# Attention sums normalised by way of DMAs in place of TensorE transposes, and the causal mask of the wide score rows added by VectorE

## Chip, cores and metric

One core of one Trainium2 chip. The metric is the device time of one execution in microseconds; the kernel before takes 1620.77 us, the median of 3 runs (1619.95 to 1623.59).

## What is computed

A gated block on x of shape (16, 512, 256), float32. First attention with 16 heads of 16 columns: causal self-attention plus cross-attention to 64 context rows, then an output projection and a gated residual. Then a router picks 2 of 16 experts per row, and a shared path with a short convolution is added. The part that the change touches:

```python
att = jnp.where(causal[None, None], att, -jnp.inf)
y = jnp.einsum('bhqk,bhkd->bhqd', jax.nn.softmax(att, axis=-1), v)
attc = jnp.einsum('bhqd,bhkd->bhqk', qc, kc) * scale
y = y + jnp.einsum('bhqk,bhkd->bhqd', jax.nn.softmax(attc, axis=-1), vc)
y = y.transpose(0, 2, 1, 3).reshape(x.shape[0], T, C)
return y @ Wp + bp
```

## The kernel before

The attention phase goes over the 16 batches in rounds. A round works on three batches at once (`PARTS`): it projects the next one, computes scores, exponentials and value products of the current one, and finishes the one before it (output projection, layer norm, router). Kinds of rounds are "pro", "first", 14 of "mid", "last" and "post". The expert stage and a combining stage follow; they are not touched.

The 256 columns fall into two halves c = 0, 1 of 8 heads (`KC`), each half into two groups g of 4 heads. Of a half, TensorE first computes score rows for the row maxima ("sm" units, `max_unit`, L1384 to L1406). A unit for query tile qt holds (qt+1)*128 keys of n heads: n is 4, 2, 1, 1. For each, a matmul of `ident_b` with `tri` first puts the causal mask into PSUM (L1400), and the products add to it (L1403). VectorE reduces the bank to the maximum (`maxima`, L1199). GpSimd splits the maxima into three bf16 parts (`split_max`, L663), TensorE turns them ("mT"), VectorE copies them, and SyncE carries them by DRAM into the stacked operands (`max_rows`, L465).

Then `main` walks through 24 steps k of each half. Unit (c, k) means step k of half c: a score unit (L1366), the exponential by ScalarE (L869), GpSimd's zeroing of what is not causal (`mask_group`, L684, from L700), and every few steps the value products into `pv_self` and `pv_cross` (L1429, L1412). Beside step k stand other units from tables: maxima of the other half, `PREV_UNITS` for the previous batch (yT, wp, rT, rl, rk), `CUR_UNITS`, `NEXT_UNITS`, and `ROUTE_STEPS` for VectorE. The order on each engine is fixed by these tables; units with a VectorE bank take the 3 banks of `banks_v` in turn.

The value products hold, for each head, 16 rows of unnormalised output and one row of the sum of exponentials, in a strip of 32 partitions. ScalarE copies them to `usum` (L835). TensorE transposes them (`transpose_sums`, L1345: four 128x128 transposes for each of x = cross, s = self, per half and group, 32 per batch). VectorE takes the reciprocal of the sums (L1214) and multiplies (L1216) into `y` and `yc`, and GpSimd adds the two (`add_cross`, L707). At (0,1) and (0,2) of the next round TensorE transposes y (L1463, 8 per batch), VectorE copies yT (L1221), and at (0,4) to (0,7) the output projection runs (`output_projection`, L1472), with VectorE adding into `xr` (L1227).

GpSimd's order in a mid round: `split_max` of (0,1); scatter 0 of the previous batch's rows (L659, an indirect DMA); `add_cross`; scatters 1 and 2; `add_cross`; four additions into `xr` (L729); scatters 3, 4 and 5 (before the fourth, the first four must have landed); `low_parts` of half 0 (L712, 1600 columns); `mask_group` (0,0); `route_rstd` (L625); split and mask of the other group; scatters 6 and 7; `low_parts` of half 1; masks of half 1, with `split_max` between.

SyncE's order: `max_rows`(0,1); `write_parts` of half 0 (L443) and two pairs of `read_stack` (L456, L461: 7 DMAs a pair); `max_rows`(1,0); pairs 2 and 3; `max_rows`(1,1); `write_parts` of half 1; pairs 0 and 1; `max_rows`(0,0) (L469, L471); pairs 2 and 3. A DMA that waits for a semaphore stops those behind it in this order.

## Time and profile before

| what | value |
|---|---|
| median of 3 runs | 1620.77 us |
| profiled execution | 1626.62 us |
| its span in the trace | 1624.9 us |
| TensorE busy (matmuls) | 1499.1 us, 92% |
| VectorE busy | 1187.3 us, 73% |
| ScalarE busy | 855.6 us, 53% |
| GpSimd busy | 890.8 us, 55% |
| DMA, hardware queue of SyncE | 196.35 MB, 42.8% of 16 engines' span |
| maxima on VectorE (L1199) | 832 instructions, 511.7 us, mean 640 ns |
| mask matmuls (L1400) | 704 instructions, mean 249 ns |

Busy time is the union of the instructions' spans. Matmuls are pipelined, so one of 0.27 us can start 0.11 us after the last; how long one holds the engine is read from the distance of two starts. "Idle before" is the time in which an engine stood before an instruction, with the one that released it. The attention rounds end near 1170 us of the span; the two later stages take the rest.

### The profile page before, as it was taken

The numbers are of one execution on the slowest core, as the hardware profiler recorded it, in microseconds if no ns is written. First come the engines' busy times: TensorE is split into PE (matmuls) and PEld (weight loads), VectorE is DVE, ScalarE is ACT, GpSimd is POOL, SyncE is SP. The second block draws the span as 40 slices with busy tenths as digits, with TensorE's granted clock in tenths as the row PEclk, the third lists the DMA queues.
The fourth block names the chain that finished last, engine by engine and source line by source line (L and its number), as shares of the span: only waits on it lengthen the run. The fifth ranks groups of instructions, "written<-read, shape, count | busy, mean of one in ns | idle before, by whom it ended". The sixth has DMA issues, their size and how long they took to land.

```text
span 1624.9 us, 35849 instructions
## 1 busy us (share of the span) xinstructions
PE 1499.1 (92%) x11219; PEld 952.3 (59%) x11219; DVE 1187.3 (73%) x3093; ACT 855.6 (53%) x1823; POOL 890.8 (55%) x1529
## 2 busy tenths in 40 slices
PE   4999999999999999999999999999988988988696
PEld 2556555555655555565555556555447777877474
DVE  5777787877778787777878787788544555654897
ACT  3365665666566566655656665665503232322455
POOL 2244556464655646555564646556544545655573
PEclk8899999999999999999999999999989999999898
DMA  6754544555554455555445555545735764544797
GB/s 169 189 141 123 159 151 142 170 158 146 154 155 151 142 172 148 154 146 163 146 134 176 159 147 142 169 150 160 218 127 159 227 197 145 151 142 139 238 314 231
DMA packets 190613, 268.30 MB, mean 165 GB/s; under 512 B 33048, under 2 KB 136224, under 8 KB 190432
## 3 DMA queue, kind: packets, MB, share of 16 engines
q1 hardware_dynamic: 154208, 196.35, 42.8%
q0 software_dynamic: 12960, 36.51, 6.2%
q10 hardware_dynamic: 23264, 33.19, 6.0%
q8 instruction: 94, 1.54, 0.4%
q14 instruction: 87, 0.71, 0.2%
HBM read 160.28 MB, written 105.66 MB: 164 GB/s over the span
## 4 chain that ended last, share of the span: by engine, by line
PE 71%; DVE 11%; ACT 7%; issue 4%; POOL 3%; DMA 2%; SPq 1%; DVEq 0%; another core or an unknown queue 0%; POOLq 0%; ACTq 0%
PE scalar_bank L1355 10%; PE pv_self L1429 9%; PE scalar_bank L1366 8%; PE vector_bank L1909 7%; PE vector_bank L1403 6%; PE vector_bank L1345 4%; PE vector_bank L1314 4%; PE vector_bank L1400 4%; PE vector_bank L1472 3%; DVE nmax L1199 3%; PE pv_cross L1412 3%; PE vector_bank L1445 2%; PE pv_self L1917 2%; ACT q L808 2%; ACT parts L817 2%
## 5 line engine op out<-in xcount | busy, mean ns | idle before, releaser
L1199 DVE TENSOR_REDUCE nmax<-vector_bank 128x1 f32<-128x384 f32 (+4 forms) x832 | 511.7, 640 | 86.8 <-PE vector_bank L1403 80.7
L869 ACT ACTIVATE pt<-scalar_bank 128x512 f32<-128x512 f32 x640 | 355.3, 599 | 220.4 <-PE scalar_bank L1366 216.0
L700 POOL TENSOR_SCALAR_AFFINE_SELECT pt<-pt 128x256 f32<-128x256 f32 (+1 forms) x640 | 229.6, 375 | 212.3 <-ACT pt L869 204.8
L1366 PE MATMUL scalar_bank<-stack 99*64 99x512 bf16 (+4 forms) x1280 | 282.9, 321 | 1.7 <-ACT ct L869 0.6
L1403 PE MATMUL vector_bank<-stack 96*128 96x128 bf16 (+3 forms) x1024 | 243.6, 301 | 0.0
L1743 POOL DMA_INDIRECT rows<-pt x142 | 139.1, 980 | 124.0 <-DVE pt L1869 81.2
L1400 PE MATMUL vector_bank<-tri,ident_b 128*128 128x128 bf16 (+2 forms) x704 | 175.1, 249 | 15.0 <-DMA stack<-qk_scratch 10.9
L1355 PE MATMUL scalar_bank<-xnT,w_qk 128*128 128x512 f32 x384 | 184.7, 605 | 1.1 <-ACT xnT L794 1.1
L659 POOL DMA_INDIRECT rows<-xn,slot x128 | 132.9, 1039 | 52.9 <-issue 27.9
L1429 PE MATMUL pv_self<-pt,vst 128*32 128x512 f32 (+3 forms) x2048 | 161.1, 438 | 0.1
L1400 PEld LDWEIGHTS vector_bank<-tri,ident_b 128*128 128x128 bf16 x704 | 67.4, 97 | 151.7 <-DVE nmax L1199 79.0
L1909 PE MATMUL vector_bank<-pt 128*128 128x128 f32 x1136 | 150.2, 275 | 1.1 <-DVE pt L1840 1.1
L712 POOL TENSOR_TENSOR parts<-q,parts 128x1600 bf16<-128x1600 f32 x30 | 96.9, 3230 | 95.1 <-ACT parts L824 94.7
L1909 PEld LDWEIGHTS vector_bank<-pt 128*128 128x128 f32 x1136 | 138.2, 192 | 1.6 <-ACT pt L1757 1.3
L1366 PEld LDWEIGHTS scalar_bank<-stack 99*128 99x128 bf16 (+1 forms) x1280 | 102.8, 101 | 59.4 <-ACT pt L869 19.6
L808 ACT ACTIVATE q<-scalar_bank,bias 128x512 f32<-128x512 f32 (+1 forms) x128 | 75.4, 589 | 107.1 <-PE scalar_bank L1355 102.5
L1403 PEld LDWEIGHTS vector_bank<-stack 96*128 96x128 bf16 x1024 | 95.7, 99 | 50.8 <-issue 25.4
L1757 ACT ACTIVATE pt<-scalar_bank 128x256 f32<-128x256 f32 x142 | 54.8, 386 | 102.5 <-PE scalar_bank L1896 78.6
L1429 PEld LDWEIGHTS pv_self<-pt,vst 128*32 128x32 f32 x2048 | 52.4, 109 | 83.0 <-issue 61.4
L1355 PEld LDWEIGHTS scalar_bank<-xnT,w_qk 128*128 128x128 f32 x384 | 68.6, 194 | 52.4 <-issue 50.5
L1862 DVE TENSOR_TENSOR pt<-pt,vector_bank 128x128 f32<-128x128 f32 x142 | 40.2, 283 | 80.0 <-ACT pt L1764 70.6
L1137 DVE TENSOR_TENSOR q<-q,parts 128x512 f32<-128x512 f32 (+1 forms) x128 | 78.2, 612 | 22.4 <-ACT parts L817 18.1
(304 smaller groups left out, 2699.7 us busy)
## 6 DMA issues: line engine op xcount, KB each, us to landing
qk_scratch<-parts SPq DMA_DIRECT2D x31, 1200.0 KB, 4.9
stack<-qk_scratch SPq DMA_DIRECT2D x120, 192.0 KB, 3.0
pt<-rows SPq DMA_DIRECT2D x142, 132.0 KB
stack<-qk_scratch SPq DMA_DIRECT2D x248, 72.0 KB, 2.6
pt<-rows SPq DMA_DIRECT2D x16, 1024.0 KB, 6.1
stack<-qk_scratch SPq DMA_DIRECT2D x124, 128.0 KB, 3.1
stack<-qk_scratch SPq DMA_DIRECT2D x240, 36.0 KB, 2.2
xt<-in_x_dram ACTq DMA_DIRECT2D x15, 512.0 KB
```

Of the source, the lines that this page charges most:

```text
L659: pool.indirect_dma_start(out=rows[:, :], out_offset=bass.IndirectOffsetOnAxis(ap=slot[:, i:i + 1], axis=0), in_=src[:, i % QT, :], in_off ...
L700: pool.affine_select(out=v, in_=v, compare_op=ALU.is_ge, fill=0.0, base=0, pattern=pat, channel_multiplier=-1).then_inc(masked, 1)
L808: act.activation(q32[:, cols], bank(kind, ("proj", c, i))[:, 0:cols.stop - cols.start], ACT.Identity, bias=bias[:, 2 * i + c:2 * i + c + 1 ...
L869: act.activation(dst, bank(kind, ("st", c, k))[:, :], ACT.Exp, scale=SCALE).then_inc(scalar_drained, 1)
L1199: dve.tensor_reduce(dst, src, axis=AX, op=ALU.max, negate=True).then_inc(vector_drained, 1)
L1355: last = pe.matmul(ps[:, :], wq[("q", "cq", "k")[i]][:, k, c, :], xnT[:, k, :], start=(k == 0), stop=(k == KC - 1))
L1366: return pe.matmul(out, stack[c][0:rows, head, key0:key0 + nk], stack[c][0:rows, head, q0:q0 + nq], start=True, stop=True, **kw)
L1400: pe.matmul(ps[:, 0:n * w].rearrange("p (h t) -> p h t", t=w)[:, :, qt * P:w], ident_b[:, :], tri[:, 0:n, :], start=True, stop=False, skip ...
L1403: last = pe.matmul(ps[:, i * w:(i + 1) * w], stack[c][0:STACK, h0 + i, qt * P:(qt + 1) * P], stack[c][0:STACK, h0 + i, K0:K0 + w], start=F ...
L1429: last = pe.matmul(pv_self[32 * j:32 * j + 32, kt * P:T], vst[:, kt, c, HEAD_GROUP * g + j, :], src, start=(kt == KT_ORDER[0]), stop=(kt = ...
L1743: pool.indirect_dma_start(out=self.rows[:, :], out_offset=bass.IndirectOffsetOnAxis(ap=self.xg[r][:, self.C:self.C + 1].bitcast(U32), axis=0),
L1909: last = pe.matmul(psGU[q][:, m * P:(m + 1) * P], self.staged[q][:, c, m, :], self.xT[q][:, c, :], start=(c == 0), stop=(c == KC - 1))
```

## The change

**Sums.** ScalarE stores `usum` of a group to DRAM (`store_sums`, four DMAs a batch, 512 KB each: at (1,0) and (1,9) for half 0, at the end of the round for half 1). SyncE loads the rows of sums as a tile of 128x64 and the rows of outputs as `packed` of 128x1024, with 16 columns of 8 heads on 128 partitions (`read_sums`). VectorE inverts the tile (`invert_sums`: half 0 at (1,15), half 1 in the next round after the first subtraction). SyncE stores the inverses (`write_inverse`) and loads them back, each head's row repeated for its 16 partitions (`read_inverse`). GpSimd multiplies 1024 columns and adds the two halves of 512 (`outputs`), which gives yT in the layout that the projection wants; `wp` is loaded in the matching order of rows, as two DMAs. `transpose_sums`, `normalise`, `add_cross`, `transpose_output` and `output_transposed` are gone.

**Tables.** wp moves from (0,4) to (0,8), the router's steps by 2 to 4 steps later. `outputs` of half 1 stands before the third mask of (0,0), of half 0 at the end of the round.

**Mask.** For query tiles 2 and 3 (n = 1) the mask matmul goes. VectorE adds `tri` (now zero but for its last block) to the PSUM bank and takes the negated maximum in one instruction, which also writes the bank.

```diff
-PREV_UNITS = {(0, 1): ("yT", 0), (0, 2): ("yT", 1), (0, 4): ("wp", 0), (0, 5): ("wp", 1), (0, 6): ("wp", 2), (0, 7): ("wp", 3),
-              (0, 17): ("rT", 0), (0, 18): ("rT", 1), (0, 19): ("rT", 2), (0, 20): ("rT", 3), (0, 22): ("rl",), (1, 12): ("rk",)}
+PREV_UNITS = {(0, 8): ("wp", 0), (0, 9): ("wp", 1), (0, 10): ("wp", 2), (0, 11): ("wp", 3),
+              (0, 20): ("rT", 0), (0, 21): ("rT", 1), (0, 22): ("rT", 2), (0, 23): ("rT", 3), (1, 0): ("rl",), (1, 14): ("rk",)}
+ROUTE_EXP = (1, 3)
+SUMS_INVERTED = (1, 15)
...
+            def read_sums(s, c):
+
+                n = normalised(s, c)
+                for g in range(2):
+                    sp.wait_ge(sums_stored[c][g], 16 * (s + 1))
+                if n > 1:
+                    sp.wait_ge(inverse_stored, 16 * (n - 1))
+                rows = uscr[c].rearrange("g (j r) w (k i) -> g j r w k i", r=32, i=SUM_RUN)[:, :, D, :, :, :]
+                sp.dma_start(sums[:, :], rows.rearrange("g j w k i -> (w k) (g j) i")).then_inc(sums_in, 16)
+                if n > 1:
+                    sp.wait_ge(y_added, YADD.credit + n - 1)
+                rows = uscr[c].rearrange("g (j r) w t -> g j r (w t)", r=32)[:, :, 0:D, :]
+                sp.dma_start(packed[:, :, :].rearrange("p w t -> p (w t)"),
+                             rows.rearrange("g j d x -> d (g j) x")).then_inc(packed_in, 16)
+
+            def write_inverse(s, c):
+
+                n = normalised(s, c)
+                sp.wait_ge(sums_inverted, n)
+                if n > 2:
+                    sp.wait_ge(inverse_in, 16 * (n - 2))
+                sp.dma_start(iscr[c].rearrange("h w (k i) -> (w k) h i", i=SUM_RUN), sums[:, :]).then_inc(inverse_stored, 16)
+
+            def read_inverse(s, c):
+
+                n = normalised(s, c)
+                sp.wait_ge(inverse_stored, 16 * n)
+                if n > 1:
+                    sp.wait_ge(scaled, n - 1)
+                rows = iscr[c].rearrange("h w t -> h (w t)").unsqueeze(0).to_broadcast([D, HU, 2 * T])
+                sp.dma_start(inverse[:, :, :].rearrange("p w t -> p (w t)"), rows).then_inc(inverse_in, 16)
...
+                if prev:
+                    read_sums(b - 1, 1)
+                    write_inverse(b - 1, 1)
+                    read_inverse(b - 1, 1)
                 if cur:
                     max_rows(kind, b, 0, 1)
...
+                if cur:
+                    read_sums(b, 0)
+                if cur and not nxt:
+                    write_inverse(b, 0)
+                    read_inverse(b, 0)
...
                     for pair in range(HU // 2):
                         if pair == 2:
+                            if cur:
+                                read_inverse(b, 0)
                             max_rows(kind, b, 0, 0)
                         read_stack(kind, b, 1, pair)
+                        if pair == 0 and cur:
+                            write_inverse(b, 0)
...
+                    if k == 4 and (c, g) == (0, 0) and PARTS[kind][0]:
+                        outputs(kind, b, 1)
...
+            def outputs(kind, b, c):
+
+                n = normalised(b - 1 if c == 1 else b, c)
+                pool.wait_ge(packed_in, 16 * n)
+                pool.wait_ge(inverse_in, 16 * n)
+                pool.sem_inc(passed, 1)
+                pool.tensor_tensor(packed[:, :, :], packed[:, :, :], inverse[:, :, :], ALU.mult).then_inc(scaled, 1)
+                if c == 0 and PARTS[kind][0]:
+                    pool.wait_ge(vector_filled, VU.upto(kind, b, ("wp", QT - 1)))
+                pool.wait_ge(scaled, n)
+                pool.sem_inc(passed, 1)
+                pool.tensor_tensor(yT[:, c, :], packed[:, 0, :], packed[:, 1, :], ALU.add).then_inc(y_added, 1)
...
                     mask_group(kind, b, 1, 1)
+                    outputs(kind, b, 0)
...
+            def store_sums(kind, b, c, g):
+
+                act.wait_ge(pv_drained, PV.upto(kind, b, ("s", c, g)))
+                if b > 0:
+                    act.wait_ge(sums_in, 16 * normalised(b - 1, c))
+                    act.wait_ge(packed_in, 16 * normalised(b - 1, c))
+                act.dma_start(uscr[c, g], usum_all[:, 2 * g:2 * g + 2, :]).then_inc(sums_stored[c][g], 16)
...
+                    elif n == 1:
+                        w = (qt + 1) * P
+                        late = tri[:, 3 - qt:4, :].rearrange("p a k -> p (a k)")
+                        dve.tensor_tensor_reduce(ps[:, 0:w], ps[:, 0:w], late, -1.0, BIG, ALU.add, ALU.min,
+                                                 nmax[c][:, qt, h:h + 1, 0]).then_inc(vector_drained, 1)
+                        continue
...
+            def invert_sums(s, c):
+                dve.wait_ge(sums_in, 16 * normalised(s, c))
+                dve.reciprocal(sums[:, :], sums[:, :]).then_inc(sums_inverted, 1)
...
             def output_projection(kind, b, t):
                 if t == 0:
-                    pe.wait_ge(vector_drained, VU.upto(kind, b, ("yT", KC - 1)))
+                    pe.wait_ge(y_added, YADD.upto(kind, b, 1))
...
-                if cur:
-                    transpose_sums(kind, b, c, 0, "x")
-                    if c == 1:
-                        pv_cross_products(kind, b, 1, 1)
-                        for kt in KT_ORDER:
-                            pv_self_products(kind, b, 1, 1, kt)
-                    if c == 1 or not nxt:
-                        transpose_sums(kind, b, c, 0, "s")
+                if cur and c == 1:
+                    pv_cross_products(kind, b, 1, 1)
+                    for kt in KT_ORDER:
+                        pv_self_products(kind, b, 1, 1, kt)
```

## Rows read from the trace of the kernel before

**Rows 1.** The page, part 4: the chain of waits, by engine.

```profile
PE 71%; DVE 11%; ACT 7%; issue 4%; POOL 3%; DMA 2%; SPq 1%; DVEq 0%; another core or an unknown queue 0%; POOLq 0%; ACTq 0%
```

**Rows 2.** One stretch: busy us of PE, PEld, DVE, ACT, POOL; clock; DMA share; GB/s.

```profile
510.00:581.00 71.00, 69.28 (x573) 40.65 (x570) 56.95 (x155) 43.92 (x87) 41.53 (x80) 1.00 0.52 155
```

**Rows 3.** Chain in order of time (start, us, what); timeline of TensorE (start, us, what).

```profile
564.43 0.87 PE vector_bank L1472 x4
...
583.79 0.44 PE vector_bank L1345 x4
...
518.07 0.22 PE L1400 MATMUL vector_bank<-tri,ident_b 128*128 128x128 bf16 x1
518.13 0.33 PE L1403 MATMUL vector_bank<-stack 96*128 96x384 bf16 x1
```

**Rows 4.** Timeline of TensorE: units (1,9), (0,8), (1,9).

```profile
531.16 0.38 PE L1366 MATMUL scalar_bank<-stack 99*128 99x512 bf16 x1
...
568.73 0.38 PE L1366 MATMUL scalar_bank<-stack 99*128 99x384 bf16 x2
...
602.14 0.38 PE L1366 MATMUL scalar_bank<-stack 99*128 99x512 bf16 x1
```

**Rows 5.** VectorE's groups by form, 100 to 1200 us: busy, mean ns, idle before.

```profile
L1199 DVE TENSOR_REDUCE nmax<-vector_bank 128x1 f32<-128x512 f32 x238 | 158.3, 680 | 22.6 <-PE vector_bank L1403 22.6
L1216 DVE TENSOR_TENSOR y<-vector_bank,recip_s 128x256 f32<-128x256 f32 x63 | 26.7, 424 | 2.2
L993 DVE TENSOR_TENSOR vst<-vector_bank,bv 128x512 f32<-128x512 f32 x30 | 20.7, 691 | 22.3 <-PE vector_bank L1314 20.0 <-issue 2.3
L1221 DVE COPY yT<-vector_bank 128x512 f32<-128x512 f32 x32 | 20.4, 679 | 1.6 <-PE vector_bank L1463 1.6
L1214 DVE RECIPROCAL recip_s<-vector_bank 128x16 f32<-128x16 f32 x63 | 16.0, 254 | 52.7 <-PE vector_bank L1345 36.0 <-issue 16.6
L1080 DVE MATCH_VALUE_LOAD topi<-top,prob 128x8 f32 x64 | 4.7, 74 | 0.1
```

**Rows 6.** Timeline of GpSimd, last mask to low parts (idle and releaser in brackets).

```profile
542.64 2.08 POOL L700 TENSOR_SCALAR_AFFINE_SELECT pt<-pt 128x128 f32<-128x128 f32 x5
545.79 0.24 POOL L675 CAST mparts<-nmax 128x32 bf16<-128x32 f32 x1 [1.06 <-DVE nmax L1199]
...
553.74 0.72 POOL L707 TENSOR_TENSOR y<-y,yc 128x256 f32<-128x256 f32 x1 [1.37 <-DVE y L1216]
...
563.28 3.23 POOL L712 TENSOR_TENSOR parts<-q,parts 128x1600 bf16<-128x1600 f32 x1
566.46 1.62 POOL L700 TENSOR_SCALAR_AFFINE_SELECT pt<-pt 128x128 f32<-128x128 f32 x5
```

**Rows 7.** Timeline of ScalarE and of SyncE's DMA issues.

```profile
531.58 0.60 ACT L869 ACTIVATE pt<-scalar_bank 128x512 f32<-128x512 f32 x1 [1.23 <-PE scalar_bank L1366]
...
534.83 1.26 SPq L456 DMA_DIRECT2D stack<-qk_scratch  x3
...
538.07 2.63 SPq L456 DMA_DIRECT2D stack<-qk_scratch  x3
540.74 1.83 SPq L461 DMA_DIRECT2D stack<-qk_scratch  x4
...
551.30 2.09 SPq L461 DMA_DIRECT2D stack<-qk_scratch  x4
```

**Rows 8.** DMA issues by kind, 440 to 1007 us: KB, median us to landing.

```profile
stack<-qk_scratch SPq DMA_DIRECT2D x126, 36.0 KB, 2.2
turned_rows<-xT ACTq DMA_DIRECT2D x8, 512.0 KB, 3.8
```

**Rows 9.** End of the attention rounds: timelines, and a stretch with its clock.

```profile
1170.52 1.85 PE L1345 MATMUL vector_bank<-ident,usum 128*128 128x128 f32 x12
...
1185.49 0.25 POOL L625 TENSOR_SCALAR rstd<-mv 128x4 f32<-128x4 f32 x1
...
1190.00:1200.00 10.00, 9.39 (x25) 5.95 (x25) 4.05 (x28) 1.20 (x2) 2.21 (x4) 0.51 0.25 94
```

## What the change will do to the time

> **What bounds the kernel now.** I read the chain of waits first: TensorE holds 71% of it [rows 1]. Then the busy times of one 71 us stretch, the period of one batch: TensorE 69.28 us at a granted clock of 1.00, VectorE 56.95, ScalarE 43.92, GpSimd 41.53, DMA share 0.52 [rows 2]. So a batch is TensorE's program end to end, and the other engines have 14 to 29 us of slack each, as sums. But all run in a fixed order, so what counts is not the sum but whether a value is there when its reader comes. I therefore fix three marks of TensorE in the timeline: unit (1,9) of batch b at 531.16, unit (0,8) of the next round at 568.73, unit (1,9) again at 602.14 [rows 4]: the period is 70.98 us.
>
> **What goes from TensorE.** Four transposes of a 128x512 tile take 0.44 us in the chain, 0.11 each; the mask matmul before a 384-wide product holds TensorE 0.06 us (518.07 to 518.13) [rows 3]. Per batch 32 + 8 transposes and 32 of the 44 mask matmuls go: 40 x 0.11 + 32 x 0.06 = 6.3 us. Were nothing else late, the period would be 64.7 us.
>
> **VectorE.** Removed per batch: 8 reciprocals of 0.25, 8 products of 0.42, 2 copies of 0.68 = 6.7 us. Added: 2 reciprocals of 64 columns, 0.25 to 0.7 each. 32 maxima become two-input instructions on PSUM with a mask in SBUF, written back to PSUM. No row shows that form. From below: no better than the reduction of 512 columns, 0.68, since the copy of as many takes 0.68 too. From above: reduction plus a PSUM-and-SBUF sum done apart, 0.68 + 0.69 = 1.37. I take 0.75, nearest the two-input row of 0.69 [rows 5]; that is +0.07 x 32 = 2.2 us, at most +22. VectorE then stays near 57 - 6.7 + 0.8 + 2.2 = 53 us, with room.
>
> The Trainium skill, "VectorE: DVE Perf Modes", section "Two Vector instructions with no wait between them", says that an operation which also writes out its accumulator is two instructions. By its rule the sum would hold 32 more short ones; at the 0.074 us of the shortest helper instruction here, a value load, 2.4 us per batch, close to what I took. No run here shows it yet.
>
> **The new route of the sums.** Instead of 2 us of transposes and products, each half batch goes: ScalarE copies and stores 512 KB, SyncE loads the 64-column sums and the packed rows, VectorE inverts, SyncE stores the inverses and loads them repeated (512 KB), GpSimd multiplies 1024 columns and adds 512, and then TensorE projects, from (0,8). It ends in a wait that TensorE takes in order: at (0,8) everything behind `wp 0` (scores, maxima, router) stands until `y_added`. I follow half c = 0 of batch b, counted from TensorE's unit (1,9):
> - ScalarE finishes the exponential of (1,9) 1.0 us later (531.58 + 0.60 against 531.16) and issues the store [rows 4, 7]. The store of 512 KB from ScalarE's queue lands in 3.8 us, a 36 KB load in 2.2 [rows 8]. Sums stored at 4.8.
> - SyncE issues two loads at some 0.43 each (3 take 1.26), to 5.7. It then has pair 0 of the stack to issue, 3.2 us (534.83 to 538.07), to 8.9. The sums (4.8 + 0.4 + 2.2 + 0.5 for VectorE) are inverted by 7.9, so the inverse is stored at 8.9 and its landing (11.3) hides under pair 1: 4.5 us here (538.07 to 542.57), 3.2 at best; I take 3.9, to 13.2. The repeated load is issued by 13.6 and, as large as the 3.8 us store, lands at 17.4; with pair 1 at its best, 16.7; I take 16.8 [rows 7, 8].
> - GpSimd has masked the last tile of (1,23) by 13.6 today and about 12.5 then, so it stands until 16.8. From there its own order rules. Between its last mask (544.72) and the end of the low parts (566.51) lie 21.8 us; less the wait of 1.06 for the maxima, less 1.37 for VectorE's y, and less two additions of 0.72, 17.9 us remain, scatters and their landing among them [rows 6]. Added: two `outputs`. From 256 columns in 0.72 and 1600 in 3.23, 1.87 ns a column: 2.15 + 1.20 + 0.3 of waits between = 3.7 each. Two masks lie before the second (0.7). Sum 17.9 + 0.7 + 7.4 = 26.0. `y_added` at 16.8 + 26.0 = 42.8.
>
> TensorE on its own comes to (0,8) much earlier. From (0,8) to the next (1,9) are 33.4 us now [rows 4]; 0.45 of it stands before the wait; the projection moves in (4 x 0.87 = 3.5) and 12 transposes and 16 masks leave (2.3): 34.1. The rest of 64.7 is 30.6, so TensorE would wait 12 us per batch. Loop: 42.8 + 34.1 = **76.9 us, 5.9 more than now**.
>
> The loop does not grow when TensorE has spare time, so the 6.3 us that it saves are gone entirely. A second wait lies inside it: SyncE today issues pairs 2 and 3 until 553.39 (551.30 + 2.09), 22.2 after (1,9) [rows 7]; with four more issues (1.7) and a start 1.1 later the sums of c = 1 are asked for at 25 and in at 27.6, while VectorE comes to `invert_sums` at about 22.5 in its queue, and maxima and subtractions stand behind it. TensorE stands some 4 of its 12 us there. The price is hidden in the other wait; if that one were gone, this one would cost about 4 us alone.
>
> The Trainium skill, "DMA: Bandwidth & Descriptors", section "Anatomy of one DMA", gives about 2.0 us per DMA plus its bytes at 436 GB/s; an estimate from it is 3.2 us for each 512 KB transfer against my 3.8. It speaks against the change, which puts four transfers in line, and by it the loop would be 75.7.
>
> **The ends.** 14 full periods carry the loop: 14 x 5.9 = 83 us. The first batch has no earlier sums: -4. In the last attention round the low parts (3.2) are absent on GpSimd, but so are the projections that gave cover: +6. After the last sums, today 1170.5 to the router's rstd at 1185.49, GpSimd's scatters hide all [rows 9]. The new route after that point: copies 1.3, store 3.8, load 2.6, invert 0.5, store 2.4, load 3.8, GpSimd 3.7, projection and statistics 5.3 = 23.4 against 15.0: +8.4, call it 9. Sum: 83 - 4 + 6 + 9 = **+94 us**. The profiled execution takes 1626.62, so 1721 on its basis; it lies 5.9 above the median of the runs, so **1715 us**.
>
> **Bounds of this forecast.** Low: the inverse is there when GpSimd has masked (12.5 instead of 16.8) and TensorE wins back 0.6: 72.0, so +14 + 11 = 1646; two scatter landings that overlap more would make 1625. High: landings 2.5 us longer under a DMA share that rises (4 MB more per batch) and a lower clock after each wait. In the end stretch, where TensorE has gaps, the granted clock is 0.51, the 1.2 GHz level [rows 9]; if the first work after the wait runs so, I take 1.5 us. That makes 80.9 and 1771; with a dearer maximum on the way, 1790.
>
> **Rivals.**
> - *The route is covered* (chance 0.15). For it: no engine is full but TensorE, and the sums leave a whole half batch ahead. It needs `y_added` at 30.6, not 42.8, thus GpSimd's 26 us must shrink to about 14; its own rows speak against it. Worth 15 x -6.3 + 9 = -86: 1535 us.
> - *The wait eats just what is saved* (0.05): `y_added` near 37, so 71 us per batch, 1620 us. Against it: even without waiting for the inverse it is 38.5.
> - *The two-input maximum is dear* (0.05), at 1.37: +0.69 x 32 = 22 us of VectorE per batch, 73 us busy. It would decide from about 1.2 us an instruction on; 16 of them lie between (0,8) and (1,9), so the loop grows by up to 11 us to 88: about 1870 us.
> - My forecast, *the inverse chain and GpSimd's order set the period* (0.75): slower. The one mechanism decides from 37 us after (1,9) on.
>
> **Numbers.** Differences under 0.2% can't be told from none. Faster 0.15, same 0.05, slower 0.75 + 0.05 = 0.80. The range from 1600 to 1790 leaves out the covered case (0.15) and the dear maximum (0.05); the forecast's own is 1625 to 1790.
>
> **What would show it.** Right: a period of 75 to 81 us; TensorE idle before the first projection at (0,8), ended by GpSimd's addition into yT, 5 to 12 us long; VectorE idle before the reciprocal of 128x64 of c = 1, ended by a DMA; TensorE busy under 64 us per batch. Wrong: no idle time before the projection and a period under 70; then GpSimd's 26 us or the 16.8 for the inverse were too long, and the times at which its addition into yT ends, against unit (1,9), say which. A two-input maximum over 1.0 us would make the third rival right.

## The result, and the profile after

The changed kernel takes 1903.15 us (median, 1893.26 to 1910.19) against 1623.56 us for the kernel before on the same chip: a ratio of 1.1714 with a 95% interval of 1.1686 to 1.1743. The direction was forecast, the size was not: 1715 was said, with 1790 as the upper end. The spans of the profiled executions are 1901.5 and 1624.9 us.

The page of the kernel after: busy times, the granted clock and DMA share in 40 slices, and the chain of waits by engine.

```profile
PE 1490.8 (78%) x10067; PEld 897.2 (47%) x10067; DVE 1146.2 (60%) x3349; ACT 854.0 (45%) x1823; POOL 955.7 (50%) x1529
...
PEclk8898898979797988979797989888796899999898
DMA  7674746566574747475665747465763367445597
...
PE 46%; DMA 13%; DVE 13%; issue 10%; SPq 8%; POOL 6%; ACT 4%; DVEq 0%; POOLq 0%; ACTq 0%; another core or an unknown queue 0%
```

TensorE held 71% of the chain [rows 1] and holds 46% now; DMA landings and SyncE's issues together hold 21%. Five of nine stretches of one batch and the sum of all nine (columns as in rows 2; it answers to that row):

```profile
628.00:638.00 10.00, 9.33 (x84) 4.27 (x86) 8.79 (x41) 6.12 (x12) 3.76 (x12) 1.00 0.78 238
638.00:648.00 10.00, 9.09 (x102) 5.41 (x95) 5.74 (x17) 5.63 (x13) 3.14 (x8) 1.00 0.94 250
648.00:658.00 10.00, 6.63 (x25) 2.97 (x24) 2.37 (x3) 4.47 (x7) 7.71 (x10) 1.00 0.78 209
658.00:668.00 10.00, 6.42 (x23) 2.85 (x24) 6.87 (x21) 5.33 (x12) 7.54 (x10) 0.51 0.64 184
668.00:678.00 10.00, 4.53 (x26) 3.27 (x25) 2.37 (x5) 1.72 (x4) 7.94 (x11) 0.67 0.54 181
...
sum 86.00, PE 68.46 PEld 36.95 DVE 54.10 ACT 43.91 POOL 45.49; mean PE 7.61 PEld 4.11 DVE 6.01 ACT 4.88 POOL 5.05
```

The batch takes 86 us where 71 were needed. In the second stretch the DMA engines are 0.94 busy, in the third to fifth TensorE stands for 12 us, and behind its waits its granted clock is at and near the 1.2 GHz level. The marks of TensorE (answering to rows 4), then what VectorE, GpSimd and SyncE do between them (rows 6, 7):

```profile
627.94 0.38 PE L1411 MATMUL scalar_bank<-stack 99*128 99x512 bf16 x1
661.58 0.50 PE L1449 MATMUL vector_bank<-stack 96*128 96x384 bf16 x1 [6.94 <-DVE nmax L1270]
674.29 2.08 PE L1509 MATMUL vector_bank<-w_p,yT 128*128 128x256 f32 x4 [5.47 <-POOL yT L763]
714.13 0.38 PE L1411 MATMUL scalar_bank<-stack 99*128 99x512 bf16 x1
...
660.42 0.55 DVE L1278 RECIPROCAL sums<-sums 128x64 f32<-128x64 f32 x1 [7.77 <-DMA sums<-sum_scratch]
648.32 2.35 POOL L758 TENSOR_TENSOR packed<-packed,inverse 128x1024 f32<-128x1024 f32 x1 [6.91 <-issue]
685.80 0.23 POOL L672 TENSOR_SCALAR rstd<-mv 128x4 f32<-128x4 f32 x1 [3.86 <-DVE mv L1099]
```

The forecast's two waits of TensorE are there: at the projection (5.47, ended by GpSimd's addition into yT) and behind VectorE's `invert_sums` of half 1 (6.94). The chain of waits through the same stretch (start, us, what; shorter pieces left out) shows what lies ahead of them:

```profile
637.21 5.75 DMA inverse_scratch<-sums
642.98 0.54 SPq L505
643.56 4.77 DMA max_scratch<-mT
648.35 0.77 SPq L472
...
657.58 2.81 DMA sums<-sum_scratch
660.42 0.56 DVE sums L1278
661.00 2.72 DMA inverse_scratch<-sums
663.74 4.27 DMA inverse<-inverse_scratch
...
670.50 2.31 POOL packed L758
...
672.98 1.27 POOL yT L763
```

It runs through SyncE's queue: the store of half 0's inverses lands 5.75 us after its issue, then goes the repeated load, then the store of the row maxima, which lands after 4.77 us, only then pairs 2 and 3, and only then, 29.6 us after unit (1,9), the load of half 1's sums (25 was forecast). Two of these pieces weigh less than they look. While the inverses are on their way SyncE issues pair 1 until 642.05, so it stands for 0.9 us only, and in 10 of 14 rounds not at all. And half 1's inverse is in at 668.01, while GpSimd comes to its product at 670.47 by its own order: in this batch that order ends the loop, as the prediction has it. The store of the maxima is waited out in full. In the kernel before the same store had landed 1.6 us after its issue, in a stretch with about half the DMA share (SyncE's two issues there, and the stretches with their DMA share):

```profile
542.61 0.42 SPq L469 DMA_DIRECT2D max_scratch<-mT  x1
544.20 0.72 SPq L471 DMA_DIRECT2D stack<-max_scratch  x1
...
531.00:541.00 10.00, 9.91 (x89) 5.08 (x88) 8.67 (x30) 5.75 (x11) 4.18 (x13) 1.00 0.70 219
541.00:551.00 10.00, 9.62 (x109) 5.96 (x107) 6.18 (x15) 4.83 (x11) 7.29 (x16) 1.00 0.49 130
```

### The profile page after: what moved, and what is told of

Same layout as the page of the kernel before. It is cut to its first block, busy times and chain, and to the rows that moved or that the text cites. A ratio compares the mean times of both kernels' runs of the same rounds, so it can differ in the third digit from the quotient of the medians.

```text
span 1901.5 us, 34001 instructions
## 1 busy us (share of the span) xinstructions
PE 1490.8 (78%) x10067; PEld 897.2 (47%) x10067; DVE 1146.2 (60%) x3349; ACT 854.0 (45%) x1823; POOL 955.7 (50%) x1529
## 4 chain that ended last, share of the span: by engine, by line
PE 46%; DMA 13%; DVE 13%; issue 10%; SPq 8%; POOL 6%; ACT 4%; DVEq 0%; POOLq 0%; ACTq 0%; another core or an unknown queue 0%
PE vector_bank L1933 6%; PE scalar_bank L1400 6%; PE scalar_bank L1411 5%; PE vector_bank L1509 5%; PE pv_self L1475 4%; PE vector_bank L1449 4%; SPq L462 3%; DMA inverse<-inverse_scratch 3%; DMA max_scratch<-mT 3%; DMA inverse_scratch<-sums 3%; PE vector_bank L1367 2%; SPq L457 2%; DVE nmax L1270 2%; DMA sums<-sum_scratch 2%; POOL packed L758 2%
## 5 line engine op out<-in xcount | busy, mean ns | idle before, releaser
L1449 PE MATMUL vector_bank<-stack 96*128 96x128 bf16 (+3 forms) x1024 | 261.6, 325 | 105.6 <-DVE nmax L1270 103.6
L1263 DVE CUSTOM_DVE_ANT_0 vector_bank<-vector_bank,tri 128x384 f32<-128x384 f32 (+1 forms) x512 | 313.3, 632 | 36.8 <-PE vector_bank L1449 34.2
L1411 PE MATMUL scalar_bank<-stack 99*64 99x512 bf16 (+4 forms) x1280 | 314.0, 357 | 14.2 <-ACT pt L930 10.9
L1270 DVE TENSOR_REDUCE nmax<-vector_bank 128x2 f32<-128x512 f32 (+2 forms) x320 | 214.2, 679 | 113.9 <-PE vector_bank L1449 92.0
L1509 PE MATMUL vector_bank<-w_p,yT 128*128 128x256 f32 x256 | 97.1, 518 | 128.1 <-POOL yT L763 95.1
L1411 PEld LDWEIGHTS scalar_bank<-stack 99*128 99x128 bf16 (+1 forms) x1280 | 110.6, 108 | 117.8 <-ACT pt L930 35.3
L758 POOL TENSOR_TENSOR packed<-packed,inverse 128x1024 f32<-128x1024 f32 x32 | 74.9, 2340 | 129.9 <-issue 88.1
L1509 PEld LDWEIGHTS vector_bank<-w_p,yT 128*128 128x128 f32 x256 | 59.7, 258 | 138.3 <-POOL yT L763 97.2
L1284 DVE TENSOR_TENSOR xr<-vector_bank,xr 128x256 f32<-128x256 f32 x64 | 27.2, 425 | 161.1 <-PE vector_bank L1509 159.9
L879 ACT ACTIVATE parts<-q 128x512 bf16<-128x512 f32 (+1 forms) x128 | 67.4, 527 | 91.8 <-DVE q L1204 91.8
L1278 DVE RECIPROCAL sums<-sums 128x64 f32<-128x64 f32 x32 | 17.7, 552 | 145.3 <-DMA sums<-sum_scratch 138.9
```

Of the source, the lines that this page charges most:

```text
L1263: dve.tensor_tensor_reduce(ps[:, 0:w], ps[:, 0:w], late, -1.0, BIG, ALU.add, ALU.min, nmax[c][:, qt, h:h + 1, 0]).then_inc(vector_drained, 1)
L1270: dve.tensor_reduce(dst, src, axis=AX, op=ALU.max, negate=True).then_inc(vector_drained, 1)
L1411: return pe.matmul(out, stack[c][0:rows, head, key0:key0 + nk], stack[c][0:rows, head, q0:q0 + nq], start=True, stop=True, **kw)
L1449: last = pe.matmul(ps[:, i * w:(i + 1) * w], stack[c][0:STACK, h0 + i, qt * P:(qt + 1) * P], stack[c][0:STACK, h0 + i, K0:K0 + w], start=( ...
L1509: last = pe.matmul(ps[:, 0:C], yT[:, k, t * P:(t + 1) * P], wp[:, k, :], start=(k == 0), stop=(k == KC - 1))
```

## The experiments

All runs in one table. They ran on several chips; each ratio is to the kernel before on the same chip, whose median lay between 1622.55 and 1628.31 us. The period is the mean over 13 rounds (the first of 14 is left out) of the distance between two units (1,9) in TensorE's timeline; the next two columns are its two parts, on either side of the first projection matmul (`wp 0`, which stands at (0,4) in kernels with the old route, at (0,8) or (0,13) in the others). The last column is the way from the last unit (1,9) to the last batch's projection.

| run | median us | ratio to before, 95% | period | (1,9) to wp 0 | wp 0 to (1,9) | last part |
|---|---|---|---|---|---|---|
| before | 1623.56 | 1 | 71.1 | 33.1 | 38.0 | 75.5 |
| after | 1903.15 | 1.169 to 1.174 | 87.5 | 47.3 | 40.2 | 124.7 |
| mask_only | 1632.71 | 1.003 to 1.007 | 71.7 | 33.0 | 38.7 | 74.9 |
| sums_only | 1905.74 | 1.169 to 1.174 | 88.2 | 48.2 | 40.0 | 121.8 |
| gps_order | 1870.56 | 1.148 to 1.154 | 85.1 | 44.7 | 40.3 | 119.1 |
| c1_early | 1925.88 | 1.181 to 1.188 | 88.8 | 49.0 | 39.8 | 125.3 |
| both_moves | 1848.54 | 1.134 to 1.141 | 83.1 | 43.0 | 40.1 | 122.2 |
| late_scatter | 1880.19 | 1.155 to 1.162 | 85.6 | 42.8 | 42.8 | 122.4 |
| free | 1837.02 | 1.126 to 1.135 | 82.4 | 34.7 | 47.7 | 123.2 |
| fill | 1888.13 | 1.155 to 1.169 | 86.5 | 47.8 | 38.8 | 123.5 |
| scatter_last | 1849.73 | 1.138 to 1.145 | 83.3 | 42.5 | 40.8 | 121.9 |
| wp_later | 1777.63 | 1.092 to 1.103 | 79.2 | 44.9 | 34.3 | 115.7 |
| wp_later_ends | 1775.27 | 1.087 to 1.097 | 79.6 | 45.1 | 34.5 | 111.8 |
| after_ends | 1895.88 | 1.163 to 1.171 | 87.4 | 47.3 | 40.1 | 116.0 |
| rows_early | 1811.07 | 1.110 to 1.118 | 80.8 | 46.1 | 34.7 | 119.4 |
| rows_early_fill | 1815.32 | 1.109 to 1.121 | 81.6 | 46.3 | 35.3 | 119.2 |
| traffic | 1739.42 | 1.063 to 1.072 | 78.3 | 33.2 | 45.1 | 86.2 |
| traffic_rows | 1715.87 | 1.051 to 1.059 | 77.3 | 33.2 | 44.1 | 81.4 |
| traffic_spread | 1646.40 | 1.008 to 1.016 | 71.7 | 33.8 | 37.9 | 89.8 |

### The two parts of the change, one at a time

mask_only is the kernel before with VectorE's mask; sums_only is the changed kernel without it:

```diff
-                    elif n == 1:
-                        w = (qt + 1) * P
-                        late = tri[:, 3 - qt:4, :].rearrange("p a k -> p (a k)")
-                        dve.tensor_tensor_reduce(ps[:, 0:w], ps[:, 0:w], late, -1.0, BIG, ALU.add, ALU.min,
-                                                 nmax[c][:, qt, h:h + 1, 0]).then_inc(vector_drained, 1)
-                        continue
```

> The kernel before with the mask part of the change alone: VectorE adds the mask and takes the maximum for query tiles 2 and 3, the 32 mask matmuls per batch go; the sums stay with TensorE's transposes. Theory (the loss comes from the route of the sums alone): TensorE bounds each batch and gets 32 x 0.06 = 1.9 us back, so 1.9 x 15 = 28 us faster than before, near 1595, period near 69. Rival (the two-input maximum is dear): the changed kernel's trace shows one at 0.56 to 0.70 us with 0.14 of accumulator read that overlaps; if it still hurts, by VectorE as the bound, no gain or slower, period 71 or more.

> The changed kernel with the mask matmuls and the plain maxima restored: the route of the sums alone. Theory (a latency loop through the sums): the loop stays; of the restored 1.9 us of TensorE per batch only what lies between the projection wait and unit (1,9), some 1.0 us, lengthens it: 14 to 28 us slower than the changed kernel, near 1920. Rival (VectorE's new maxima and their bank writes carry a part of the loss, by the late maxima splits): faster than the changed kernel by 20 us or more.

The whole loss is the route of the sums: without the mask part the time is the same within the intervals. The 14 to 28 us that the restored mask matmuls were expected to cost in sums_only did not come (1905.74 against 1903.15, and from the projection to (1,9) 40.0 against 40.2). But the mask part is no gain either: alone it costs 0.5% (0.3 to 0.7), and the expected 28 us did not come. Two sums of mask_only's windows, one round of 71.0 us and one of 72.7, and two stretches inside the second:

```profile
sum 71.00, PE 68.37 PEld 38.66 DVE 57.88 ACT 43.98 POOL 41.35; mean PE 4.27 PEld 2.42 DVE 3.62 ACT 2.75 POOL 2.58
...
588.08:592.62 4.54, 4.54 (x34) 3.64 (x33) 3.57 (x12) 1.94 (x4) 1.53 (x5) 0.80 0.62 140
592.62:597.17 4.55, 4.55 (x19) 2.29 (x18) 2.07 (x5) 1.32 (x2) 1.59 (x4) 0.83 0.53 139
...
sum 72.70, PE 70.08 PEld 39.43 DVE 57.93 ACT 43.98 POOL 41.31; mean PE 4.38 PEld 2.46 DVE 3.62 ACT 2.75 POOL 2.58
```

TensorE is busy 0.9 us less than in rows 2 and VectorE 0.9 us more, and the round is as long as before (71.0): what TensorE no longer works it spends waiting. The waits that the profile names grow by 0.5 us per batch, all of them for VectorE's banks (17.3 against 12.9 us over 389 to 1000 us); the rest must lie in shorter gaps, which no view shows. And 5 of 14 rounds are 1.7 us longer, with a granted clock of 0.80 to 0.83 over 9 us; before, 1 of 14 is (72.64). So 71 us was not TensorE's sum alone, and the 64.7 us of the prediction had no ground for at least these 1.9.

### Which wait sets the loop

gps_order moves one step of GpSimd; c1_early moves half 1's DMAs in SyncE's order; both_moves does both.

```diff
 # gps_order
                     last.then_inc(xres_ready, 1)
+                    outputs(kind, b, 0)
...
                     mask_group(kind, b, 1, 1)
-                    outputs(kind, b, 0)
 # c1_early
                             max_rows(kind, b, 0, 0)
+                            if cur:
+                                ask_sums(b, 1)
                         read_stack(kind, b, 1, pair)
...
+                        if pair == 2 and cur:
+                            write_inverse(b, 1)
```

> The changed kernel with one step moved: GpSimd's outputs of half 0 go from the end of the round to after its additions into xr in the next round, so that GpSimd no longer stands 6.9 us for the inverse of half 0. Theory (two chains end at the same addition into yT, GpSimd's order and half 1's own DMA chain, whose inverse lands 5 us after its load issued at 663.74 in the walked batch, at about 668.5, while outputs of half 1 start at 670.47): only about 2 us per batch come back, 20 to 35 us in all, near 1875, and GpSimd then waits for the inverse of half 1. Rival (the inverse of half 0 alone sets the loop): the whole 6.9 us come back, 97 us in all, near 1806.

> The changed kernel with half 1's DMAs earlier in SyncE's order: the load of its sums goes ahead of pair 2 of the stack in its own round (8 us sooner) and the store of its inverses ahead of pair 3. Theory: VectorE's wait of 7.8 us at the reciprocal of half 1 and TensorE's of 6.9 us behind it go, but GpSimd's order still ends at the same time, so TensorE's wait at the projection grows from 5.5 to about 12 us and the period stays within 1 us: total within 15 us of the changed kernel. Rival (the wait on VectorE is a price of its own): 7 us per batch come back, about 100 us in all.

> The changed kernel with both moves together: GpSimd's outputs of half 0 after its additions into xr in the next round, and half 1's sums and inverses earlier in SyncE's order. In the run with GpSimd's move alone (period about 85) GpSimd stands 2.97 us ahead of its low parts for ScalarE, which stands behind TensorE's wait of 5.8 for VectorE; half 1's early DMAs take that wait away. Theory (several chains of like length meet at the addition into yT, each hides the next): 3 us per batch less than with GpSimd's move alone, period 82 to 84, total 1820 to 1850, unless GpSimd's wait for the landing of its fourth scatter, 2.1 us there and 5.1 in the run with the early DMAs alone, grows again and eats it. Rival (each wait has a price of its own): the 5.8 us of VectorE's wait come back whole, period 79, about 1785.

gps_order took the time that was expected: GpSimd's 6.9 us of waiting are gone and 2.4 us per batch come back. But GpSimd's new wait is not for half 1's inverse, as had been expected, but ahead of the low parts, for ScalarE behind TensorE behind VectorE's reciprocal:

```profile
651.61 0.50 PE L1449 MATMUL vector_bank<-stack 96*128 96x384 bf16 x1 [5.80 <-DVE nmax L1270]
655.59 3.22 POOL L768 TENSOR_TENSOR parts<-q,parts 128x1600 bf16<-128x1600 f32 x1 [2.97 <-ACT parts L879]
663.22 2.08 PE L1509 MATMUL vector_bank<-w_p,yT 128*128 128x256 f32 x4 [4.44 <-POOL yT L763]
```

In c1_early VectorE's wait and TensorE's first wait went, as expected, and TensorE's second wait grew by more than the first had been. The whole kernel is 23 us slower, which neither theory had. Its GpSimd and TensorE:

```profile
675.03 0.13 POOL L696 IOTA xn<- 128x4 int32 x1 [5.13 <-DMA rows<-xn,slot]
...
685.32 2.07 PE L1525 MATMUL vector_bank<-w_p,yT 128*128 128x256 f32 x4 [15.92 <-POOL yT L779]
```

GpSimd stands 5.1 us until its first four scatters have landed, where it stood 1.7 in the changed kernel: the fourth, issued at 668.91, now flies beside the packed and the repeated load (issued at 667.08 and 667.73). both_moves fell inside its range; the rival in which each wait has a price of its own (1785) is out.

late_scatter puts scatters 3 to 5 behind the masks of (0,0), scatter_last puts 3 to 7 behind the second maxima split, and free takes TensorE's wait at the projection away (it leaves the attention output out of the result up to the last batch):

```diff
 # late_scatter, on both_moves
-                    for i in range(0, 4) if kind == "post" else range(3, 6):
+                    for i in range(0, 4) if kind == "post" else ():
...
                     mask_group(kind, b, 0, 0)
+                    for i in range(3, 6) if prev else ():
+                        scatter(b - 1, i)
 # free, on late_scatter
-                if t == 0:
+                if t == 0 and kind == "post":
                     pe.wait_ge(y_added, YADD.upto(kind, b, 1))
 # scatter_last, on both_moves, with the first two lines of late_scatter
-                    for i in (6, 7):
+                    for i in range(3, 8):
```

> Both moves, and GpSimd's scatters 3 to 5 go from ahead of the low parts to after the masks of group (0,0), behind the additions into yT. Theory: GpSimd's chain to the addition into yT loses 3 issues of about 1.2 us, a small iota and the wait for the landing of the first four scatters, 6 to 8 us, but half 1's inverse then ends the chain, so 5 to 7 us per batch come back against both moves alone: period 76 to 78, total 1730 to 1770. Rival (the period is set by TensorE's slower work after each wait and by the DMAs, not by GpSimd's order): under 2 us per batch, total within 30 us of both moves.

> The kernel of the run before this one, but in the rounds up to the last attention round TensorE does not wait at the projection: GpSimd's additions write back into packed and the projection multiplies a yT of zeros, so the attention output is left out of the result until the last batch; all instructions and DMAs stay. It measures the period if the new route were covered. The prediction put it at 64.7 us (the period before less 6.3 us of TensorE). Theory after the run of the mask part alone, where 1.9 us of TensorE were exchanged one for one for waits on VectorE's banks: 66 to 69 us. Rival (TensorE's sum sets it): 64.5 to 65.5.

> Both moves, and GpSimd's scatters 3 to 7 together behind the second maxima split (1,1), so that neither the addition into yT nor the split that TensorE waits for at (0,16) (7.8 us in the run without a wait at the projection) has them ahead. Theory (several chains in parallel): from unit (1,9) to the projection half 1's DMA chain still takes 42.7 us, as in both moves (42.9) and with the scatters behind the masks (42.7); only the stretch from the projection to the next (1,9), 40.1 in both moves, gets 1 to 2 us shorter. Period 81 to 82.5, total 1820 to 1845. Rival (GpSimd's order is the one bound): 6 to 8 us per batch come back against both moves, total near 1750.

late_scatter was expected to win 80 to 120 us and lost 32; free, without any wait at the projection, still takes 82.4 us per batch where at most 69 were expected. In late_scatter the win stays out because the way from (1,9) to the projection gets no shorter (42.8 against 43.0), and the loss comes behind the projection, where free loses too. Free's TensorE shows it at the transposes of the maxima at (0,16):

```profile
652.21 0.31 PE L1398 MATMUL vector_bank<-ident_b,mparts 128*96 128x128 bf16 x1 [7.84 <-issue]
```

They need GpSimd's split, and the split had come behind the late scatters (3.8 us per batch in late_scatter). So free does not measure the covered route: it has a new wait of its own, and with scatter_last's order it was not run. With the scatters behind the split (scatter_last) that wait is down to 1.5 us, as in both_moves, and the period is that of both_moves (83.3, 83.1), a little over the 81 to 82.5 that were expected: from (1,9) to the projection it takes 42.5 to 43.0 in all three kernels, whatever GpSimd's order is. In both kernels with late scatters GpSimd stands some 3 us for half 1's inverse, so there the DMA chain sets this length.

### The projection later, and the last round

```diff
 # wp_later, on scatter_last; the router's steps move likewise
-PREV_UNITS = {(0, 8): ("wp", 0), (0, 9): ("wp", 1), (0, 10): ("wp", 2), (0, 11): ("wp", 3),
+PREV_UNITS = {(0, 13): ("wp", 0), (0, 14): ("wp", 1), (0, 15): ("wp", 2), (0, 16): ("wp", 3),
 # after_ends, on the changed kernel, and wp_later_ends, on wp_later
                     experts.load_weights(sp, 0)
+                    read_sums(b, 0)
+                    write_inverse(b, 0)
+                    read_inverse(b, 0)
...
                     experts.load_weights(sp, 1)
```

> The run before this one with the projection and the router's steps five steps later: wp 0 at (0,13) in place of (0,8). Nothing gets faster; TensorE only has five more steps of the batch, 1.34 us each (33.4 us over 25 steps in the kernel before), to do ahead of the wait. Theory (a latency loop whose length is that from (1,9) to the addition into yT, 42.7 us, and from the projection to the next (1,9)): the second part shrinks by 6.7 us to 33, period 75 to 77, total 1735 to 1765. Rival (TensorE, VectorE or the clock set the period by their sums): no change against the run before this one.

> The run before this one, and in the last attention round SyncE asks for the sums and moves the inverses of half 0 ahead of the second block of expert weights, and those of half 1 ahead of the third (the changed kernel has them behind: VectorE waits 17.6 us for the sums of half 0 and 9.7 for those of half 1 there). Theory: the stretch from the last unit (1,9) to the last projection, 119 to 125 us in all runs with the new route so far against 75.5 before, gets 10 to 15 us shorter, and the total with it. Rival (the expert weights are needed as early as they are asked for): what is won there is lost in the expert stage behind, total within 3 us of the run before this one.

> The changed kernel with the same change of SyncE's order in the last attention round and nothing else. Theory: the rounds keep their period of 87.5; only the last stretch gets 10 to 15 us shorter, total 1885 to 1893. Rival: no change.

wp_later brought 72 us and is, with wp_later_ends, the fastest kernel with the whole new route, but its period is 79.2 where at most 77 was expected: TensorE no longer waits at the projection at all, and the next thing is late, the row maxima of (0,1). Here are its wait and, from the chain, the store that it stands behind:

```profile
620.70 1.06 PE L1429 MATMUL scalar_bank<-stack 99*64 99x512 bf16 x4 [3.87 <-DMA stack<-max_scratch]
...
612.01 5.81 DMA max_scratch<-mT
```

The queue is not what delays them: SyncE issues this store 32.3 us after (1,9) (mean of 13 rounds), before the change 33.0. But it lands after 6.1 us in place of 1.9, since two loads of 512 KB, the packed and the repeated one, were issued in the 1.2 us ahead of it. So this wait is a landing that company makes longer.

Both fell short of the expected 10 to 15 us. after_ends shortened the last part by 8.7 us (124.7 to 116.0), the total by 7 with overlapping ranges of the single runs; in wp_later_ends 3.9 us of the last part went and the total can't be told from wp_later. So the expert weights ahead of the sums are one piece of the loss at the end, not most of it.

### The DMAs without anyone waiting for them

What were the last 8 us per batch of wp_later? rows_early lets SyncE do the maxima first; traffic puts all DMAs of the new route into the kernel before, where no engine uses what they bring. SyncE waits for their landings as in the changed kernel, and ScalarE must wait for its stores before it writes `usum` again.

```diff
 # rows_early, on wp_later (ask_packed and read_inverse go behind)
                 if cur:
                     max_rows(kind, b, 0, 1)
+                if prev:
...
 # traffic, on the kernel before; likewise for half 0, and the four stores on ScalarE
+                if prev:
+                    read_sums(b - 1, 1)
+                    write_inverse(b - 1, 1)
+                    read_inverse(b - 1, 1)
                 if cur:
                     max_rows(kind, b, 0, 1)
```

> The run with the projection five steps later, and in SyncE's order the row maxima of (0,1) go ahead of half 1's packed load and repeated load. Theory (the wait moved on to the next DMA in SyncE's order): TensorE's 3.9 us at (0,12) shrink by 2 to 3, since the maxima are stored 1.2 us earlier and not together with two loads of 512 KB; half 1's inverse lands later but has 2.5 us to spare. Period 76 to 78, total 1735 to 1765. Rival (the clock or VectorE sets the period there): within 10 us of the run before.

> The kernel before, untouched in all its arithmetic, with the DMAs of the new route added at the places that they have in the changed kernel (four stores of 512 KB on ScalarE's queue; on SyncE's queue two loads of sums, two packed loads of 512 KB, two small stores and two repeated loads of 512 KB per batch); SyncE waits for their landings in the same order, but no other engine reads what they bring; the repeated load goes into the tile of the packed one. Theory (the loss is latency: engines that wait for these DMAs in order): the DMAs alone cost 0 to 3 us per batch, period 71 to 74, total 1625 to 1670. Rival (the queues and their bandwidth are the bound: longer landings of everything else and SyncE's longer order): 6 us per batch or more, total 1710 or above.

Both theories fell. rows_early is slower: the store of the maxima, issued at the same 32.3 us, now lands after 1.7 us and TensorE's wait at (0,12) is gone, but the store of the parts, now right behind the repeated load, lands after 9.0 us in place of 4.7, and a wait of 5.87 at the projection is back. And traffic costs 7.1 us per batch, 113 us in all, with nobody waiting for a sum: the rival had said 6 or more, by longer landings and SyncE's longer order. ScalarE shows no wait for its stores. Its SyncE and TensorE, and the stretch in which half 0's transfers fly:

```profile
591.43 0.67 SPq L483 DMA_DIRECT2D max_scratch<-mT  x1
597.60 0.77 SPq L485 DMA_DIRECT2D stack<-max_scratch  x1
...
605.43 0.56 SPq L496 DMA_DIRECT2D sums<-sum_scratch  x1
...
608.39 0.56 SPq L509 DMA_DIRECT2D inverse_scratch<-sums  x1
611.33 0.53 SPq L517 DMA_DIRECT2D packed<-inverse_scratch  x1
611.91 0.58 SPq L483 DMA_DIRECT2D max_scratch<-mT  x1
615.76 0.76 SPq L485 DMA_DIRECT2D stack<-max_scratch  x1
...
618.73 1.06 PE L1444 MATMUL scalar_bank<-stack 99*64 99x512 bf16 x4 [4.75 <-DMA stack<-max_scratch]
...
584.00:594.00 10.00, 9.62 (x109) 5.97 (x107) 6.18 (x15) 4.84 (x11) 7.28 (x16) 1.00 1.03 229
```

Two causes are mixed there. SyncE waits out two landings ahead of the maxima of (0,1) (605.4 to 611.3), so their store goes 37.2 us after (1,9) (mean) where it went at 33.0: 4.2 us late. And with other transfers beside it it lands after 4.4 us in place of 1.9: 2.5 us more. Together that is 6.7 of the 7.1 us. Two runs change SyncE's order alone, with every transfer kept:

```diff
 # traffic_rows, on traffic
+                if cur:
+                    max_rows(kind, b, 0, 1)
                 if prev:
                     read_sums(b - 1, 1)
...
 # traffic_spread, on traffic
                     write_parts(kind, b, 0)
+                    if prev:
+                        read_sums(b - 1, 1)
                     read_stack(kind, b, 0, 0)
+                    if prev:
+                        write_inverse(b - 1, 1)
                     read_stack(kind, b, 0, 1)
+                    if prev:
+                        read_inverse(b - 1, 1)
```

> The kernel before with all DMAs of the new route and nobody waiting for them, as in the traffic run, but in SyncE's order the row maxima of (0,1) go ahead of half 1's chain (load of sums, packed load, store of inverses, repeated load). If SyncE's order is what costs: the maxima are asked for at about 33 us after unit (1,9), as before (564.08 - 531.16), TensorE's wait at (0,12) goes, period 71 to 72.5, total 1625 to 1650. If the load on the DMA engines costs: the landings stay long, period 75 or more, total 1690 or above.

> The kernel before with all DMAs of the new route and nobody waiting for them, and half 1's chain spread in SyncE's order: the maxima of (0,1) and the store of the parts first, then the loads of sums and of packed rows, pair 0, the store of inverses, pair 1, the repeated load. If the landings that SyncE's queue waits out are what costs: TensorE's wait for the stack goes, period 71 to 73, total 1625 to 1655. If the load on the DMA engines costs: period 75 or more, total 1690 or above.

traffic_rows came out as its text had said for the load on the DMA engines (77.3, 1715.87), not for SyncE's order. The maxima are asked for at 33.0 us again and land after 1.7, and the wait moved to the next thing in the queue, the stack of half 0 for the next batch, whose loads are issued from 620.74 to 628.28. Behind it stands the store of the parts (1200 KB):

```profile
630.71 0.63 PE L1481 MATMUL vector_bank<-stack 96*128 96x128 bf16 x4 [5.86 <-issue]
...
612.37 8.28 DMA qk_scratch<-parts
```

Again it is both: the store goes 42.8 us after (1,9), before the change 35.4, and it lands after 8.3 us, since the repeated load of 512 KB was issued 0.7 us ahead of it. The median is 7.8 here and 4.6 before.

traffic_spread shows that neither is a matter of the bytes. With the same transfers, and each landing of half 1's chain covered by issues of others, the period is 71.7 us, with a higher DMA share over this stretch than any other kernel here (0.75; the next is 0.70) and an undisturbed clock (stretch 100 to 1100 us: traffic_spread, then the changed kernel, then the kernel before):

```profile
100.00:1100.00 1000.00, 964.66 (x7860) 567.57 (x7916) 790.72 (x2121) 612.25 (x1199) 567.14 (x1110) 1.00 0.75 211
```

```profile
100.00:1100.00 1000.00, 795.46 (x5729) 429.57 (x5727) 622.20 (x1940) 507.94 (x999) 519.03 (x913) 0.88 0.61 176
```

```profile
100.00:1100.00 1000.00, 975.77 (x7987) 573.00 (x7984) 796.48 (x2148) 618.11 (x1211) 577.67 (x1118) 1.00 0.52 152
```

Of the 7.1 us per batch, 6.6 go with SyncE's order, and about 0.5 is left. The order does two things at once, and no run parts them: it sets which landings the queue waits out, and which transfers fly side by side (the store of the parts lands after 5.2 us in traffic_spread, 7.8 in traffic_rows). A long landing alone costs nothing where it has room: the first store of maxima behind (1,9) lands after 5.6 us in traffic_spread too (2.0 before), and is issued 5.2 us later than before.

### The clock

```diff
 # fill, on the changed kernel; spin(ps, n) issues n matmuls of ident_b with tri into ps
+                    if kind == "mid":
+                        spin(ps, SPIN_Y)
                     pe.wait_ge(y_added, YADD.upto(kind, b, 1))
```

> The changed kernel with filler on TensorE in the mid rounds: 24 matmuls of 128x512 bf16 into the free scalar bank ahead of the fifth early maximum (where TensorE stands 6.9 us for VectorE) and 20 into the claimed vector bank ahead of the wait for the addition into yT (where it stands 5.5), 0.22 us each at full clock, so 5.3 and 4.4 us of work inside the waits. Nothing is removed. Theory (after each wait TensorE runs at a granted clock of 0.5 to 0.8 for some 20 us, which costs 2.8 us per batch between the projection and the next unit (1,9)): the granted clock stays near 1.00, period 2 to 3 us shorter, total 25 to 45 us faster than the changed kernel. Rival (the clock costs nothing, as VectorE and GpSimd pace TensorE there anyway): no change or slower by what of the filler sticks out.

> The run before this one with filler on TensorE in the mid rounds: 6 matmuls of 128x512 bf16 ahead of the fifth early maximum and 12 ahead of the wait for the row maxima at (0,12), 0.22 us each at full clock, 1.3 and 2.6 us of work inside waits. If the low clock behind the waits costs what the granted clock says (0.63 to 0.86 over some 26 us, up to 6 us per batch), the period falls by 3 to 6 us, total 1680 to 1720. Rival, by the filler in the changed kernel, which gave back 0.9 us per batch in all: 0 to 1 us, total within 15 us of the run before.

With filler in the waits the granted clock over 100 to 1100 us rises from 0.88 to 0.95 and the part from the projection to (1,9) falls from 40.2 to 38.8; the period falls by 0.9, less than half of the 2 to 3 that were expected, since the first part grows by 0.5. The total falls by 15 us (25 to 45 were expected), with overlapping ranges of the single runs. In the second pair nothing comes back (clock 0.92 and 0.94). So the low clock behind the waits is a minor term: 1.4 us on the way where it acts, about 1 us per batch, in one pair of two.

## Why the prediction was right and wrong

The mechanism of the loop stands: half 0's inverse, GpSimd's order, the addition into yT and the projection follow one another, TensorE's saved time is lost in it, and both waits are where they were put. What failed are two terms of the sum, the inverse in and the way from the projection to (1,9), and the walk of the end. The terms:

- *GpSimd from the inverse to the addition into yT*: 26.0 said, 25.9 measured (648.32 to 674.24). *Sums stored, SyncE's pair 0*: the inverse stored at 9.3 (8.9 said).
- *The inverse in*: 16.8 said, 20.4 measured (648.32 - 627.94). This step failed, by 3.6 us in three pieces: pair 1 is issued by 14.1 and not by 13.2; SyncE then stands 0.9 us, since the store of 32 KB was given 2.4 us and took 5.75; and the repeated load takes 5.3 (642.98 to 648.32) where 3.6 were left for it. The store does mostly "hide under pair 1", as was said: in 10 of 14 rounds the repeated load goes out right behind that pair. The prices of landings came from medians over stretches with a DMA share near 0.52, and here the stretch behind (1,9) has 0.94, where before it had 0.49. `y_added` came at 46.3 in place of 42.8.
- *The way from the projection to (1,9)*: 34.1 said, 39.8 measured. This step failed too, and it is the larger miss, 5.7 us. About 1.4 is the clock (fill). The 2.3 us taken off for transposes and masks should not have been: mask_only and sums_only show for the masks that such time turns into waits; for the transposes it is inferred. 1.5 is TensorE's wait for the split of (1,0), which stands behind `route_rstd`, and that behind VectorE's statistics of the projection, 3.86 us (685.80 above); in wp_later, where `route_rstd` stands behind that split, the wait is gone. The prediction put the moved steps at nothing; behind a late projection each of them is late as well. What is left of the 5.7, under 1 us, no run has separated.
- *Period*: 76.9 said, 87.5 measured over 13 rounds (86.2 in the batch walked here); 14 periods made +224 in place of +83. The stated bound of 80.9 added 2.5 us for landings, where the inverse came 3.6 late, and 1.5 for the clock, which is about right. It had nothing for the 2.3 us taken off and the 1.5 of the moved steps.
- *The ends*: -4 said for the first batch, +3.0 measured (108.6 against 105.6; mask_only, without the new route, has 109.4, so this isn't the route's). For the last round and the end +15 was said, and +49.2 measured (124.7 against 75.5). This step failed as well. The end was walked as if its DMAs had the queue to themselves; they stand behind blocks of expert weights, and VectorE waited 17.6 and 9.7 us for its two tiles of sums. after_ends gives 8.7 of it back; the rest is not taken apart.

With 3.0 + 224.4 + 49.2 = 276.6 us the three pieces give the difference of the spans.

Of the signs named beforehand the two waits came, TensorE's 5.47 us at the lower edge of the stated 5 to 12. The period did not, and neither did TensorE's busy time under 64 us per batch: it is 68.46 us in the 86, part of it at granted clocks of 0.51 and 0.67.

Of the rivals: the covered route is out (TensorE waits for `y_added`, which comes at 46.3, not at 30.6); the dear maximum is out (sums_only; and the instructions take 0.63 on average). That the measured time lies near the 1870 us of that rival is chance. The two-input maxima of the changed kernel look like this (VectorE; the wide maximum, its second instruction, the next copy):

```profile
664.71 0.73 DVE L1263 CUSTOM_DVE_ANT_0 vector_bank<-vector_bank,tri 128x512 f32<-128x512 f32 x1
665.36 0.14 DVE L1263 DVE_READ_ACCUMULATOR2_ANT nmax<- 128x1 f32 x1
665.36 0.22 DVE L1274 COPY mT<-vector_bank 96x128 bf16<-96x128 bf16 x1
```

The Trainium skill, "VectorE: DVE Perf Modes", section "Two Vector instructions with no wait between them", says that an operation that writes out its accumulator is two instructions. This trace agrees: there are two, the second of 0.14 us, and it lies over the start of the next.

The rival that was missing is the one that the last runs show: SyncE's queue as an engine of its own, and landings that grow beside large transfers. The prediction counted the issues at 0.43 us each, and for half 0 the landings, but not what stands behind a landing in the queue: the store of the maxima and pairs 2 and 3 behind the repeated load, and the maxima of (0,1), the parts and the next stack behind half 1's chain. Nor did it count that the old transfers land later beside the new ones: the first store of maxima behind (1,9) takes 5.2 us in the changed kernel (mean) where it took 2.0, that of (0,1) 3.3 where it took 1.9. Order and company together are 6.6 us per batch in a kernel in which nobody uses the sums, more than the 5.9 that was forecast for everything. How much of the 16.4 us of the changed kernel is this and how much is its loop can't be given as a sum, since each hides the other (both_moves against its two halves). And no order tried here brings the new route level with the kernel before: an early chain takes 42.5 us to the projection, and spreading it as in traffic_spread makes it later still. A projection in the second half of the batch wasn't tried.

On landings the Trainium skill, "DMA: Bandwidth & Descriptors", section "Anatomy of one DMA", gives about 2.0 us per DMA and its bytes at 436 GB/s, an estimate of 3.2 us for 512 KB. The section measures DMAs that GpSimd issues, and these are issued by ScalarE and SyncE. This case's traces have longer landings: the stores of 512 KB land after 4.5 us (median), the repeated load after 4.3 to 5.3, and 32 KB of inverses after 2.7 to 5.75.

## What to carry to other kernels

When work goes from an engine to DMAs, draw the issuing queue as one more engine, with every landing that it waits out as a duration and everything behind it as late; then take landing times from stretches as full as the new one will be, and ask of each small store with a reader behind it which large transfer was issued just ahead. The order in a queue can cost more than the transfers: here 113 us against 18 for the same ones.

In a program with fixed orders a removed wait mostly uncovers the next one. Walk on until a wait has nothing behind it before giving it a price, and test time "saved" on the busiest engine by a run with that part alone before adding it up.

## What the runs showed of the hardware that was not expected

- A store of 24 KB lands after 1.6 us at a DMA share near 0.5 and after 4.8 to 6.2 us where the share is 0.94 to 1.03; an indirect scatter's landing is waited for 5.1 us in place of 1.7 beside two loads of 512 KB.
- A store of 1200 KB lands after 7.8 us (median, traffic_rows) when a load of 512 KB was issued right ahead of it, against 4.6 before.
- A DMA share of 0.75 over a millisecond costs 0.6 us per batch (71.7 against 71.1) in traffic_spread's order; shares of 0.69 and 0.70 in the orders of traffic and traffic_rows go with 78.3 and 77.3.
- Single rounds of 71 us become 72.7 with a granted clock of 0.80 to 0.83 over 9 us, with TensorE busy 9.6 of the 10 us ahead of them, in 5 of 14 rounds of mask_only and 1 of 14 of the kernel before.
